# Windowed attention: score matmuls of 64 query columns in place of 96

## The diff under test

Key tile w (0 or 1) of a chunk gets the 64 queries that begin at 32 w, in place of all 96. The scores go to the matching 64 columns of the bank. The mask matmul still writes all 96 columns, and everything behind the scores is as it was.

```diff
                         for w in range(2):
                             for h in range(2):
-                                key = QC * c + 64 * w
-                                last = nc.tensor.matmul(PS[64 * w:64 * w + 64, 4 + h, QC * i:QC * i + QC], kT[par][64 * h:64 * h + 64, key:key + 64],
-                                                        qT[par][64 * h:64 * h + 64, QC * c:QC * c + QC], start=False, stop=True,
+                                key, lo = QC * c + 64 * w, 32 * w
+                                last = nc.tensor.matmul(PS[64 * w:64 * w + 64, 4 + h, QC * i + lo:QC * i + lo + 64], kT[par][64 * h:64 * h + 64, key:key + 64],
+                                                        qT[par][64 * h:64 * h + 64, QC * c + lo:QC * c + lo + 64], start=False, stop=True,
                                                         tile_position=(64 * h, 64 * w), skip_group_check=True)
                     last.then_inc(st_full, 1)
```

## What the kernel has to compute

```python
bk2, bv2 = (look(bk), look(bv))          # each window of 32 queries: its own 32 keys and the 32 before
mask = (it < jb) | (it > jb + w) | (jb == -1)
sim = jnp.einsum('bhwie,bhwje->bhwij', bq, bk2) * QK_SCALE
sim = jnp.where(mask, -jnp.finfo(sim.dtype).max, sim)
attn = jax.nn.softmax(sim, -1)
out = jnp.einsum('bhwij,bhwje->bhwie', attn, bv2)
```

## The kernel as it stood

| | before |
|---|---|
| median of 3 runs | 5675.37 us (5674.71 to 5675.73) |
| profiled execution, its own time | 5674.6 us |
| its span | 5672.5 us |
| mean granted TensorE clock | 0.96 |
| TensorE busy (matmul) | 5156.9 us, 91% |
| VectorE busy | 4207.5 us, 74% |
| ScalarE busy | 4014.1 us, 71% |
| GpSimd busy | 2657.0 us, 47% |
| score matmuls, L1418 | 484.2 us busy, 16896 instructions |

### Profiler output for the unedited kernel

How to read it: one execution, slowest core, us unless ns; L and a number is a source line. 1 busy time by engine, 2 the same in 40 slices (tenths; PEclk the granted TensorE clock), 3 DMA queues, 4 the chain that set the end, 5 groups by cost and what they waited for, 6 DMA issues and landing times. The chain is left out here.

```text
span 5672.5 us, 176489 instructions
## 1 busy us (share of the span) xinstructions
PE 5156.9 (91%) x68706; PEld 3769.0 (66%) x68706; DVE 4207.5 (74%) x6500; ACT 4014.1 (71%) x7192; POOL 2657.0 (47%) x2485
## 2 busy tenths in 40 slices
PE   8997995799999999999998899799999999999998
PEld 3334432587777777777776433687777777777776
DVE  7885655687777777777776788687777777777775
ACT  5784664577777777777776578677777777777775
POOL 1100100465566665566654110475656665656663
PEclk8996997899999999999999899899999999999999
DMA  0000000100000000000000000100000000000000
GB/s 13 2 2 6 2 2 9 35 20 15 19 17 18 21 17 20 16 21 19 17 21 13 4 2 2 37 19 16 20 18 16 23 16 21 15 21 17 17 22 18
DMA packets 129243, 89.14 MB, mean 16 GB/s; under 512 B 33396, under 2 KB 122000, under 8 KB 128376
## 3 DMA queue, kind: packets, MB, share of 16 engines
q1 hardware_dynamic: 128376, 77.32, 4.9%
HBM read 69.54 MB, written 1.05 MB: 12 GB/s over the span
## 5 line engine op out<-in xcount | busy, mean ns | idle before, releaser
L1746 POOL TENSOR_TENSOR cross<-raw,tab_b 128x512 f32<-128x512 f32 x768 | 998.5, 1324 | 298.8 <-ACT raw L1612 295.5
L737 DVE TENSOR_REDUCE arena<-PS 128x1 f32<-128x512 f32 (+3 forms) x1408 | 828.9, 648 | 215.9 <-PE PS L550 130.4
L1752 POOL CAST kT_b<-kT 128x512 bf16<-128x512 f32 x384 | 349.5, 910 | 1199.2 <-ACT kT L1668 1198.1
L688 ACT ACTIVATE arena<-PS 128x1024 f32<-128x1024 f32 (+1 forms) x704 | 668.8, 968 | 200.7 <-PE PS L573 124.2
L1838 DVE TENSOR_TENSOR rot<-PS,tab_a 128x512 f32<-128x512 f32 x768 | 522.7, 687 | 330.7 <-ACT raw L1612 172.0
L1612 ACT COPY raw<-PS 128x512 f32<-128x512 f32 x768 | 448.1, 592 | 270.2 <-PE PS L1463 224.1
L1861 DVE TENSOR_TENSOR rot<-rot,inv_norm 128x1024 f32<-128x1024 f32 x384 | 561.8, 1463 | 47.7 <-ACT inv_norm L1628 37.8
L1867 DVE TENSOR_TENSOR oT<-PS,rec_den 128x384 f32<-128x384 f32 (+1 forms) x576 | 298.8, 519 | 369.3 <-ACT rec_den L1646 369.0
L1854 DVE TENSOR_TENSOR rot<-rot,cross 128x1024 f32<-128x1024 f32 x384 | 560.0, 1458 | 14.9 <-POOL cross L1746 13.7
L1442 PE MATMUL PS<-PT,V 128*64 128x96 f32 x8448 | 484.4, 256 | 76.2 <-DVE oT L1867 60.6
L1463 PE MATMUL PS<-w_qk_high,x_high 128*128 128x256 f32 x1536 | 478.0, 311 | 79.0 <-issue 34.0
(11 more groups left out here) (260 smaller groups left out, 12668.8 us busy)
## 6 DMA issues: line engine op xcount, KB each, us to landing
w_qk<-in_w_pairs SPq DMA_DIRECT2D x196, 128.0 KB, 2.1
w_v<-in_w_pairs SPq DMA_DIRECT2D x100, 128.0 KB, 2.2
w_o<-in_w_out_pairs SPq DMA_DIRECT2D x192, 64.0 KB, 1.9
xs<-staged SPq DMA_DIRECT2D x24, 224.0 KB, 2.5
w<-in_L_ffn_W SPq DMA_DIRECT2D x12, 341.0 KB
q_parts<-max_rows SPq DMA_DIRECT2D x192, 2.0 KB
V<-in_c_E SPq DMA_DIRECT2D x2, 896.0 KB, 7.9
w<-in_L_ffn_W SPq DMA_DIRECT2D x24, 64.0 KB
```

Source lines behind the costliest of these rows:

```text
L688: nc.scalar.activation(PT[u % 6].rearrange("p (a n) -> p a n", a=2)[:, :, first_q:512], PS[:, 2 * (u % 2):2 * (u % 2) + 2, first_q:512], A ...
L737: nc.vector.tensor_reduce(maxima[:, 2 * m + h, qt, kh:kh + 1], bank[:, 0:keys_of(qt, kh)], AX.X, ALU.max).then_inc(bank_free, 1)
L1746: nc.gpsimd.tensor_tensor(dst[:, :, :, o:o + 32], src[:, :, :, other:other + 32], tab[:, :, o:o + 32].unsqueeze(2).broadcast_to([128, 8, 2 ...
```

## A guess before measuring

TensorE, nearly always busy in the two windowed-attention stages, was taken as the bound. Narrower scores save it 96 to 113 us; two thirds arriving, 70 us, gives 5605 us, range 5568 to 5650.

## On the chip

New time over old: 0.9954, so close to no change.

| | before | after |
|---|---|---|
| median, 5 runs each | 5675.73 us | 5650.28 us (5647.82 to 5653.38) |
| ratio to before, 95% interval | | 0.9954 (0.994 to 0.9969) |
| span of the profiled execution | 5672.5 us | 5651.5 us |
| TensorE busy | 5156.9 us | 5077.8 us |
| TensorE idle (span less busy) | 515.6 us | 573.7 us |

The change is faster by 25.5 us, 0.45%. The forecast was 70 us less, with a range of 5568 to 5650 us; the time lies 0.3 us above it, which is less than the spread of the five runs. What missed clearly is the size: 25.5 us in place of 70.

A forecast was written before the change was run, and what follows sets the result against it.

The forecast's parts named there:

- The columns set the pace of the score matmuls, not the number of instructions: Windowed-attention score matmuls: 64 columns need 13 ns, above the 9 ns instruction spacing; 96 to 113 us less on TensorE.
- The fear that the loads of 64 float32 weight columns set the pace: Score matmuls: float32 weight loads, not streams, already set the 20 ns, so nothing is gained; part of the slower case, 0.03.
- Two thirds of it reach the end: Windowed stages: of 96 to 113 us saved on TensorE, two thirds come off the kernel's time, 70 us.
- an earlier score that only lengthens TensorE's wait: Stretches like 1595 to 1619 us, VectorE busy 21.55 of 24 us, TensorE 20.88: the saving there only lengthens TensorE's wait.
- A fall of the clock as the way to the other side: Windowed stages: no gain from scores, new waits lower the granted clock a little, ending near 5690 us; chance of slower 0.03.

## Afterwards

### Why the prediction was wrong

**The columns set the pace of the score matmuls, not the number of instructions: right.** The forecast read 20 ns per instruction, 80 ns per set of four, as 96 columns passed twice at the full clock, and expected 96 to 113 us less on TensorE. Blocks of 32 fell from 0.89 to 0.69 us and blocks of 24 from 0.73 to 0.58, together 105.6 us over 192 items. The fear that the loads of 64 float32 weight columns set the pace was unfounded: starts, 20 ns apart before, now lie (0.69 - 0.225) / 31 = 15 ns apart, against 13 in the forecast. The smaller bfloat16 matmuls, four tiles of the array in turn, start 9 ns apart (24 in 0.41 us, 198 ns each). The Trainium skill, "TensorE: Matmul & The Clock Gate", section "Wait — 56ns, not 53.3ns?", states that the starts of matmuls issued back to back never come closer than about 25 ns. These go to four tiles of the array in turn, and at 9 and 15 ns their trace does not agree, so for them the measurement decides.

**Two thirds of it reach the end: wrong.** This is the step that failed. 25.5 of 105.6 us arrived, 24%. The main cause is TensorE's wait for VectorE. The value matmuls of a step need the quotient of the step before out of their bank, and VectorE takes that quotient behind other work in its own queue. Take position p = 3, the interval between two transpositions of row maxima in which the fourth pair of heads is normalised and the third pair's scores are formed. There the quotient begins 9.57 us after the start before the change and 9.58 after it, so TensorE only waits longer, 2.08 in place of 1.53 us. Over the two stages the waits ahead of the value matmuls went from 70.6 to 117.5 us. With three quarters of VectorE's adds and scalings of queries and keys left out, the same change was worth 83.1 us (5595.30 to 5512.22), and these waits grew by 6.8 us only; GpSimd had become faster by that edit too. Where there was no such wait, nearly all arrived: one interval of p = 5 fell from 20.75 to 20.22 us, 0.53 of 0.55.

**What was misread.** The forecast did name the mechanism, an earlier score that only lengthens TensorE's wait. But it confined it to stretches where VectorE's busy share is high, and let the saving pass in full wherever TensorE's is. TensorE was busy for 94% of the first stage, and still 70.6 us of waits stood ahead of the value matmuls, 1.53 us of them in an interval of p = 3 that is 21.79 us long. Such a wait takes up what TensorE saves ahead of it, unless the saving also lets VectorE come earlier. Over both stages the 24 intervals of p = 3 became 21.9 us longer, and the others 43.1 us shorter, under half of the 92 us that were saved in them. The list of waits had this row, and it was not asked which scores stood ahead of it.

**A fall of the clock as the way to the other side: right in kind, too small in size.** It was named as a little loss, in a case where the scores gain nothing. It cost 16 to 17 us, two fifths of what would have been a gain of about 42 us. The longer wait in p = 3 was followed by a stretch at half of the full clock, 1.2 GHz, in which a 256-column matmul took 0.42 us in place of 0.28, and the mean over that interval was 0.93 against 1.00. The interval grew from 21.79 to 22.87 us. With 24 more mask matmuls put into that wait the kernel took 5634.27 us, and with 96 columns put back in that position alone 5633.31 us, both with the interval back at 21.8 us. The clock records of the traces add up to 453 us at half clock before the change and 491 after it, and to 453 again with the 96 columns put back. With the wait filled they add up to 433. The Trainium skill, same page, section "Terms", prices such time at the throttled time times one less the ratio. By that rule the 38 us that the put-back columns took away are worth 19 us, and the measured 17.0 us agree roughly. The 58 us that the filled wait took away would be worth 29 us, and the measured 16.0 us do not agree.

**The account.** 105.6 us less in the score blocks; 58.1 us of it turned into idle time, 46.9 of them ahead of the value matmuls, and 26.5 into busy time elsewhere; 21.0 us are left in the span. With 96 columns put back in p = 3, busy time fell by 6.2 us (5077.8 to 5071.6), although 13.2 us of columns had come back, so about 19 of the 26.5 us are the lower clock. The rest was not traced.

**Not settled.** With the quotient put ahead of one other instruction of VectorE, the second add of the sine terms, the narrow scores were worth 65.6 us (5700.10 to 5634.54), yet the kernel with 96 columns became slower than the original. So the order of VectorE's queue bears on where TensorE waits and on how much of a saving passes; whether a better order exists was not sought. In the run with VectorE's work left out, 22.5 of the 105.6 us did not arrive either, and what held them was not found.

### What to carry to other kernels

A saving on the busiest engine passes on only up to the next place where that engine waits for another one whose timing the saving does not move. So list its waits, find which of them stand behind the saved work, and check in one interval whether the awaited instruction would come earlier too; a busy share of 94% says nothing of this. Where the saving makes a wait of one or two microseconds longer, look at the granted clock behind it: here leaving one eighth of the change undone gained 17 us.

### What the runs showed of the hardware

- Work put into a wait made the kernel faster: 24 more bfloat16 matmuls at that one place of 24 intervals took it from 5650.28 to 5634.27 us. In the interval shown, TensorE's clock stayed at 1.00 in place of 0.93.
- At that place (the value matmuls of p = 3 behind the last scores) the kernel before has 22 waits of 1.53 to 1.71 us, and none was followed by half clock in its interval. The changed kernel has 22 of 1.98 to 2.24 us, and 16 were, the one of 2.08 us shown among them. In the other batch entry of the same layer one of 2.24 us was not, so the length of one wait alone does not decide it.
- Float32 matmuls of 64 columns on four tiles of the array in turn start 15 ns apart, those of 96 columns 21 ns ((0.89 - 0.249) / 31), and bfloat16 ones of 80 columns 9 ns apart, loads included.
